# Decoder block on eight cores: the rows of Wo lifted on GpSimd, their grid step taken off as the bias of ScalarE's sums

## What was changed

The rounding is split. `lift_row` only adds the step (add, then times 1.0); the step is taken off by ScalarE, whose sum gets the negated steps `fall_o` as its bias. Two of the eight tiles are lifted on VectorE before its first maximum; six on GpSimd, four of them ahead of its steps and one each in steps 2 and 4. The sums move to two places in the head and to steps 1, 2, 3, 5, 7 and 9. The clearing of the context's tiles moves from step 16 to step 28. The total stays at step 21 and the context at step 23.

```diff
+def lift_row(eng, row, step):
+    return eng.tensor_scalar(row, row, step, 1.0, ALU.add, ALU.mult)
...
-            spacing(dve, ch, step_o[:], pos_o[:], guess[:], psW[:, GUESS_O:GUESS_O + 1], D * P)
+            ch.link(spacing(dve, ch, step_o[:], pos_o[:], guess[:], psW[:, GUESS_O:GUESS_O + 1], D * P))
+            dve.tensor_scalar(keep["fall_o"][:], step_o[:], -1.0, None, ALU.mult)
             queries_low(3)
...
-ROUNDS_FIRST, ROUNDS_EARLY, ROUND_STEPS = 2, 4, (4, 6, 8, 10)
-SUM_STEPS, TOTAL_AT = range(2, 18, 2), 21
+LIFTS_DVE, LIFTS_HEAD, LIFT_STEPS = 2, 6, (2, 4)
+SUM_STEPS, TOTAL_AT = (1, 2, 3, 5, 7, 9), 21
+CLEAR_AT = 28
...
             def sum_wo(j):
-                act.wait_ge(nat_o_round, j + 1)
+                if j < LIFTS_DVE:
+                    act.wait_ge(lifted_dve, j + 1)
+                else:
+                    act.wait_ge(lifted_pool, j - LIFTS_DVE + 1)
                 if j >= 2:
                     act.wait_ge(summed_o, j - 1)
-                act.activation(junk[:, j % 2, :], nat_o[j], ACT.Abs, accum_out=wsum_o[:, 1 + j:2 + j]).then_inc(summed_o, 1)
+                act.activation(junk[:, j % 2, :], nat_o[j], ACT.Abs, bias=fall_o[:, j:j + 1], accum_out=wsum_o[:, 1 + j:2 + j]).then_inc(summed_o, 1)
...
             lay_stack(0, 0)
+            sum_wo(0)
             lay_stack(0, 1)
+            sum_wo(1)
             lay_first_max(0)
...
                 if step in SUM_STEPS:
-                    sum_wo(SUM_STEPS.index(step))
+                    sum_wo(2 + SUM_STEPS.index(step))
...
+            def lift_wo(j):
+                pool.wait_ge(nat_o_in[j], 16)
+                lift_row(pool, nat_o[j], step_o[:, j:j + 1]).then_inc(lifted_pool, 1)
+
             ch = Chain(pool, pool_links)
+            for j in range(LIFTS_DVE, LIFTS_HEAD - 2):
+                lift_wo(j)
+            pool.wait_ge(lifted_pool, LIFTS_HEAD - 2 - LIFTS_DVE)
             pool.memset(st[96:97, 1:, 0, :], 1.0).then_inc(zeroed, 1)
             pool.wait_ge(zeroed, 1)
+            for j in range(LIFTS_HEAD - 2, LIFTS_HEAD):
+                lift_wo(j)
             for step in range(STEPS):
                 h, c = divmod(step, NT)
-                if step == 2 * PER_G:
+                if step == CLEAR_AT:
                     clear_context()
...
+                if step in LIFT_STEPS:
+                    lift_wo(LIFTS_HEAD + LIFT_STEPS.index(step))
...
-            def round_wo(j):
+            def lift_wo(j):
                 dve.wait_ge(nat_o_in[j], 16)
-                round_row(dve, nat_o[j], step_o[:, j:j + 1]).then_inc(nat_o_round, 1)
+                lift_row(dve, nat_o[j], step_o[:, j:j + 1]).then_inc(lifted_dve, 1)
...
-            for j in range(ROUNDS_FIRST):
-                round_wo(j)
-            for w in range(PER_G):
-                maxima(w)
-            for j in range(ROUNDS_FIRST, ROUNDS_EARLY):
-                round_wo(j)
-            for w in range(PER_G, FIRST):
+            for j in range(LIFTS_DVE):
+                lift_wo(j)
+            for w in range(FIRST):
                 maxima(w)
...
-                if step in ROUND_STEPS:
-                    round_wo(ROUNDS_EARLY + ROUND_STEPS.index(step))
```

More of the change, by code:

```diff
@@ L822, in attend_and_finish @@
         wm, wsum_o, nat_o, nat_o_in = keep["wm"], keep["wsum_o"], rows_of_wo(keep), keep["nat_o_in"]
-        step_o = keep["step_o"]
+        step_o, fall_o = keep["step_o"], keep["fall_o"]
         junk = sb("junk", [P, 2, D], BF16)
@@ L921, in attend_and_finish @@
         done = [sem(f"done{i}") for i in range(RAW_RING)]
-        wo_total, nat_o_round, summed_o, wo_scaled = (sem(n) for n in ("wo_total", "nat_o_round", "summed_o", "wo_scaled"))
+        lifted_dve, lifted_pool = sem("lifted_dve"), sem("lifted_pool")
+        wo_total, summed_o, wo_scaled = (sem(n) for n in ("wo_total", "summed_o", "wo_scaled"))
         ctx_in, whole_in, ctx_full = sem("ctx_in"), sem("whole_in"), sem("ctx_full")
@@ L1912, in build @@
             "step_o": sb("step_o", [P, ROWS_O], F32),
+            "fall_o": sb("fall_o", [P, ROWS_O], F32),
             "nat_o_in": [ctx.enter_context(nc.semaphore(f"nat_o_in{j}")) for j in range(ROWS_O)],
```

## What the kernel has to compute

```python
def _weight_quant(w):
    scale = 1.0 / jnp.clip(jnp.mean(jnp.abs(w)), 1e-05, None)
    q = jnp.clip(jnp.round(w * scale), -1.0, 1.0) / scale
    return w + jax.lax.stop_gradient(q - w)

def _bitlinear(x, w):
    return jnp.einsum('...i,oi->...o', _act_quant(x), _weight_quant(w))

...
scores = jnp.einsum('bgrqd,bgkd->bgrqk', qg, k) * scale
attn = jax.nn.softmax(scores, axis=-1)
out = jnp.einsum('bgrqk,bgkd->bgrqd', attn, v)
...
return _bitlinear(out, Wo)

...
x = x + _L0_attn_ref(_layernorm(x, axis=-1), ...)
x = x + _L0_xattn_ref(_layernorm(x, axis=-1), ctx_4096, ctx_4096, ...)
x = x + _L0_ffn_ref(_layernorm(x, axis=-1), ...)
```

## The kernel as it stood

| | before |
|---|---|
| time, median of 3 runs | 252.79 us (252.31 to 252.99) |
| time of the profiled execution | 253.01 us |
| span of its slowest core | 250.7 us |
| busy TensorE / VectorE / ScalarE / GpSimd | 86% / 80% / 59% / 53% |
| chain that ended last | TensorE 41%, VectorE 19%, ScalarE 11% |
| spans of the cores | 246.7 to 250.7 us |
| mean granted TensorE clock of the cores | 0.986 to 0.999 of 2.4 GHz |

### One profiled run, no edit

One profiled execution on the slowest core, in us unless ns is written; L12 is line 12 of the kernel. 1 busy time (PEld: TensorE's weight loads), 2 busy tenths in 40 slices (PEclk: granted clock), 3 DMA queues, 4 the chain that ended last, 5 costly groups with the idle time before them and its releaser, 6 DMA issues.

```text
span 250.7 us, 5554 instructions; the slowest of 8 cores (246.7 to 250.7 us)
## 1 busy us (share of the span) xinstructions
PE 214.6 (86%) x2189; PEld 138.4 (55%) x2189; DVE 201.0 (80%) x394; ACT 148.7 (59%) x243; POOL 133.1 (53%) x178
## 2 busy tenths in 40 slices
PE   5505999998779687989999989889989999999984
PEld 2103757343334345657776657456979975564651
DVE  0799987999897997999987999768986654676764
ACT  2243987663356999958886977746445734333120
POOL 0073735565224898994765699144589849002130
PEclk9999999999998999999999999799999999999999
DMA  5999999500799220225253049591000000000004
GB/s 120 307 326 294 322 310 312 224 0 0 253 212 291 87 86 9 84 86 170 84 139 100 19 91 357 176 329 61 1 3 3 3 0 3 0 0 3 1 0 169
DMA packets 11613, 31.56 MB, mean 126 GB/s; under 512 B 4162, under 2 KB 4546, under 8 KB 10948
## 3 DMA queue, kind: packets, MB, share of 16 engines
q1 hardware_dynamic: 11008, 31.07, 40.1%
q10 hardware_dynamic: 580, 0.14, 0.3%
HBM read 30.14 MB, written 1.05 MB: 124 GB/s over the span
## 4 chain that ended last, share of the span: by engine, by line
PE 41%; DVE 19%; ACT 11%; issue 3%; DVEq 0%; ACTq 0%
PE a_psO L1168 10%; DVE a_nm L1649 5%; PE a_psM L1168 5%; DVE a_lo L1653 4%; ACT a_pt L1409 4%; PE a_psM L1194 3%; PE a_psM L1077 3%; PE a_psS L1105 2%; ACT a_junk L1420 2%; PE a_psC L1168 2%; PE a_psC L1137 2%; DVE Wo L133 2%; PE a_psS L108 2%; ACT wq_hi L1414 1%; PE a_psS L1239 1%
## 5 line engine op out<-in xcount | busy, mean ns | idle before, releaser
L1585 POOL TENSOR_TENSOR a_lo<-a_pt 128x512 f16<-128x512 f32 x40 | 48.4, 1228 | 27.3 <-ACT a_pt L1409 27.2
L1409 ACT ACTIVATE a_pt<-a_psS 128x512 f32<-128x512 f32 x64 | 36.6, 586 | 11.9 <-PE a_psS L1105 11.6
L1649 DVE TENSOR_REDUCE a_nm<-a_psM 128x1 f16<-128x512 f32 x60 | 39.6, 685 | 5.0 <-PE a_psM L1077 4.8
L1105 PE MATMUL a_psS<-a_st 97*128 97x512 f16 x64 | 24.6, 385 | 4.5 <-ACT a_pt L1409 4.4
L1121 PE MATMUL a_psO<-heads,a_pt 128*128 128x32 f16 x256 | 25.3, 177 | 1.2 <-issue 1.2
L1120 PE MATMUL a_psO<-heads,a_pt 128*128 128x33 f16 x256 | 25.5, 178 | 0.3 <-DVE xt L1661 0.3
L1122 PE MATMUL a_psO<-heads,a_lo 128*128 128x33 f16 x256 | 25.3, 177 | 0.0
L1077 PE MATMUL a_psM<-a_st 96*128 96x512 f16 x60 | 22.9, 393 | 2.8 <-DVE a_nm L1649 2.3
L1120 PEld LDWEIGHTS a_psO<-heads,a_pt 128*128 128x128 bf16 x256 | 21.8, 97 | 5.2 <-issue 0.7
L1121 PEld LDWEIGHTS a_psO<-heads,a_pt 128*128 128x128 bf16 x256 | 20.8, 97 | 5.3 <-issue 1.3
L1122 PEld LDWEIGHTS a_psO<-heads,a_lo 128*128 128x128 f16 x256 | 20.6, 96 | 0.0
(11 more groups left out here) (299 smaller groups left out, 666.7 us busy)
## 6 DMA issues: line engine op xcount, KB each, us to landing
p_raw_q<-wqT SPq DMA_DIRECT2D x8, 512.0 KB, 23.0
a_raw<-woT SPq DMA_DIRECT2D x8, 512.0 KB, 3.6
xt<-x SPq DMA_DIRECT2D x4, 512.0 KB, 8.4
Wo<-wo_nat SPq DMA_DIRECT2D x4, 512.0 KB, 21.9
a_raw<-wq SPq DMA_DIRECT2D x4, 512.0 KB, 5.0
a_pt<-wout SPq DMA_DIRECT2D x4, 512.0 KB, 7.1
a_raw<-wout SPq DMA_DIRECT2D x3, 512.0 KB, 10.9
p_nat_k<-wk_nat SPq DMA_DIRECT2D x1, 1024.0 KB, 13.0
```

The lines of the kernel that those rows point to most:

```text
L1105: pe.matmul(psS[step % 2][:], st[0:97, g % ST_RING, 0, c * P:(c + 1) * P], st[0:97, g % ST_RING, 1 + pr, :], start=True, stop=True).then_i ...
L1409: act.activation(pt[:, h % 3, c, :], psS[step % 2][:], ACT.Exp).then_inc(s_free, 1)
L1585: ins = pool.tensor_tensor(lo[:, h % 3, c, :], pt[:, h % 3, c, :], pt_hi[h % 3][:, c, :], ALU.subtract)
L1649: dve.tensor_reduce(nm[:, g % 2, t, pr:pr + 1], bank_of(w)[0][:], AX.X, ALU.max, negate=True).then_inc(m_free, 1)
```

## Expected

It took VectorE at the head, then ScalarE from about 80 to 102 us, to bound the loop's first third. Terms: -1.3 - 3.1 + 0.2 + 0.5 = -3.7 us, 0.5 us taken off that gain: 249.6 us, between 247.8 and 251.9.

## Timing with the edit

The edit cost 2.1% of the run time.

The changed kernel takes 258.66 us (median of 4 runs, 256.31 to 259.47) against 252.89 us for the kernel before in the same comparison: 1.0209 of it, 95% interval 1.0135 to 1.0282. It is slower; whether by 2% or more the interval leaves open. The profiled execution took 258.65 us, with spans of 253.1 to 256.7 us on the cores; their mean granted TensorE clocks are 0.960 to 0.973, before 0.986 to 0.999.

A forecast was written before the change was run, and what follows sets the result against it.

The forecast's parts named there:

- the clearing: Clearing of the context's tiles on GpSimd: said to move to where GpSimd waits, with no term in the sum.
- The rival it named: GpSimd's lifts collide with VectorE's passes, its subtractions lag, TensorE's weighing waits: some 5 us lost, 254 us; slower 0.08.
- The first link: Start of the strongest way to slower: the lifts on GpSimd collide with VectorE's passes; no size of its own.
- The last: End of the strongest way to slower: TensorE's weighing waits as GpSimd's subtractions fall more than a head behind.
- The head: Loop's head, waits through VectorE: maxima some 1.3 us sooner, negation 0.2 us and stretched lifts 0.5 us added.
- stretched by 0.5 us: Before the loop: GpSimd's lifts run beside VectorE's first two and may stretch these by an estimated 0.5 us.
- the next maxima 1.3 us sooner: At the head: without the roundings at 71 us the maxima can start some 1.3 us sooner, not 2.16.
- the two terms: At the head: maxima some 1.3 us sooner, and VectorE's first two lifts stretched by an estimated 0.5 us.
- The negation: On the path before the loop: a new operation, an estimated 0.2 us added.
- The sums: Steps 4 to 16: of seven sums four remain after step 2, two in gaps; three fewer, 3.1 us gained.
- the stretch that ScalarE bounds: About 80 to 102 us: ScalarE has no idle time; each absolute sum holds the next exponential back 1.04 us.

## Looking back

### Why the prediction was wrong

It forecast 249.6 us, a gain of 3 us; the kernel takes 258.66 us, 1.0209 of before (1.0135 to 1.0282). By the starts of the exponentials, one per step of the attention loop, the changed kernel loses 1.5 us up to step 0, gains 1.7 us up to step 24 and 1.2 us more up to step 30, and then loses 7.7 us up to step 40. The prediction has no term for this last and largest part.

**The main cause: the clearing was taken as free, and it is not.** The prediction said that the clearing moves to where GpSimd waits, and gave it no price. It named GpSimd's idle time and not what VectorE does in that stretch. VectorE's first clip of `Wo` stands there, a scalar operation from memory to memory of 0.42 us. Beside the memsets it took 3.89 us, on every core. TensorE waited 2.61 us for VectorE, and then ran at a granted clock of 0.50 for 10 to 14 us. The loop, 1.4 us ahead of before at step 30, was 6.3 us behind at step 40. Clearing at step 16 again, with all else of the change kept, brought 254.2 us, 1.0029 of before, the clip back to 0.42 us and the end of the loop to 0.2 us behind. The larger part of the price is the clock: with TensorE's gap filled by 16 matmuls of no use, the collision and the late VectorE stayed, the clock stayed at 1.00, and the loss from step 30 to step 40 was 2.7 us instead of 7.7 us. That kernel took 252.08 us, 0.9916 of before, though its loop still ended 1.2 us later than before: the rest came from behind the loop, where seven cores fall to half clock before and only one does here.

The trace before already held the sign. Its four roundings on VectorE at the head of the loop are the same operation on tiles of the same size (first row: shortest, median and longest duration in ns, first and last start in us; then two rows of GpSimd: start us, us, what):

```profile
L133 DVE TENSOR_SCALAR Wo<-Wo,step_o x4: 795/1018/1528, 63.4 to 71.7; 128x1024 f32<-128x1024 f32 x4
...
62.72 1.37 POOL L1577 MEMSET a_st<- 1x1536 f16 x1 [2.75 <-POOLq L161]
71.30 1.35 POOL L1585 TENSOR_TENSOR a_lo<-a_pt 128x512 f16<-128x512 f32 x1 [7.21 <-ACT a_pt L1409]
```

Two of them took 0.80 us. The first, at 63.40 us beside GpSimd's memset, took 1.24 us, and the last, at 71.67 us beside its subtraction, 1.53 us.

The Trainium skill, page "SBUF — State Buffer", section "Who interferes with whom", says that VectorE in a two-port mode and GpSimd lock each other out of a shared port pair for a whole instruction, and that a `tensor_scalar` can be in such a mode while a `tensor_reduce` never is. The traces agree: beside memsets the clip went from 0.42 to 3.89 us, while a reduction took 0.69 us. The wait was longer than one instruction: it ended only with the fourth memset, and none takes over 1.80 us; here the measurement counts.

**The rival it named was not the cause.** It priced GpSimd's lifts colliding with VectorE's passes, GpSimd's subtractions falling more than a head behind and TensorE's weighing waiting. The first link held, in the head only (next paragraph). The last did not: in the attention loop of the changed kernel TensorE waits for the maxima, and on no core for GpSimd. The wait for GpSimd shows only with the clearing back at step 16: 0.8 us on seven cores and 1.8 us on one, and, where GpSimd's lifts were also made to wait for VectorE's, 1.8 us on six cores and 0.8 us on two.

**The head was mis-sized, and its clock was left out.** The prediction expected VectorE's first two lifts to be stretched by 0.5 us over the 1.95 us of the old pair, a figure for which it gave no row; they took 2.55 us, 0.6 us more. It expected the next maxima 1.3 us sooner without that stretch. Counted from the first lift, they came 0.7 us sooner than before (9.0 us against 9.7 us) on the two cores that kept the full clock, close to the 0.8 us that the two terms make together, but 0.4 to 0.5 us later on the six cores whose clock fell to half for 3.4 us, which it did not price. The first exponential came 7.2 us behind the first rounding before, and behind the first lift 7.8 us on those two cores and 8.0 to 9.1 us on the six. The negation, estimated at 0.2 us, took 0.17 us. With GpSimd's lifts held until VectorE's two were done (and the clearing at step 16) the pair took 1.42 us, no clock fell in the head, the first exponential came 6.8 us behind the first lift on all eight cores, and the time was 252.92 us against 254.2 us without that wait; this is the kernel with the mended head below.

**The sums: right in place, too large in size.** The prediction counted three sums fewer in the stretch that ScalarE bounds, 3.1 us. From step 10 to step 24 the changed kernel gains 3.4 us on before (from 3.1 us behind to 0.3 us ahead), the kernel with the mended head 4.0 us. But up to step 10 the changed kernel has six sums where the one before has four, and its chain of waits (start us, us, what; L1430 is the sum) runs through those of steps 1 and 2, while the prediction's count begins behind step 2:

```profile
78.26 0.50 ACT a_junk L1430
...
79.97 1.13 ACT a_junk L1430 x2
```

So between steps 0 and 10 the changed kernel loses 1.6 us and the one with the mended head 1.2 us. From step 0 to step 24 the net is 1.7 us gained, 2.8 us with the mended head. A sum also became longer by its bias, 1.13 us from start to the next operation against 1.04 us. In this stretch the clock takes a part too: near 90 us three cores of the changed kernel are at half clock for 3.4 us, one before, seven with the clearing back at step 16 and two with the mended head. Such a core takes 0.6 to 1.1 us longer from step 5 to step 14 than the others of its kernel.

So without the collision the change is worth nothing as it stands (1.0029 of before, 1.0002 to 1.0055, with the clearing at step 16), as the head, and the weighing's wait for GpSimd, give back what the sums bring; with the head mended it is worth 0.3% (0.9967, 0.9937 to 0.9996). What decides whether the clock falls once more right behind the loop (at 155 to 160 us before) stays open. Over all cores of the six traces the part after the last exponential has a median of 94.5 us without such a fall, 96.7 us with 3.4 us of half clock and 97.8 us with 6.8 us.

### What to carry to other kernels

Before moving GpSimd work into its own idle time, read VectorE's rows of that stretch, and compare the shortest and the longest time of one operation in the trace at hand (0.80 and 1.53 us here): a fast memory-to-memory operation of 0.42 us can become 3.89 us beside a run of memsets, and a lift pair 2.55 us instead of 1.42 us. Price a gap of TensorE in two parts, the gap (2.7 us here) and the clock behind it (5.0 us here), and look at the granted clock in the windows behind each new gap. Where a gap can't be avoided, matmuls of no use in its place can save more than the gap itself costs.

### What the runs showed of the hardware

A clip that began during one memset did not get through at the end of that memset: it began at 114.65 us and ended at 118.54 us, behind the fourth of four back-to-back memsets (to 118.25 us), where GpSimd waits for a semaphore. The fifth memset then took 0.29 us, 0.13 us in the kernel before. That the pause let the clip in is read from these times; no run moved the pause. GpSimd's subtractions were milder neighbours: 1.26 us for the same clip.

A subtraction of VectorE with two inputs ran beside a memset at its usual 0.68 us, and a reduction from PSUM at 0.69 us. So beside a memset it is VectorE's operation, not GpSimd's being busy, that makes the collision.

The same wait does not cost every core the clock: with the first clip moved, TensorE waited 1.5 us in all on each of the eight cores, and two of them then fell to half clock for 10.2 us. The Trainium skill, page "TensorE: Matmul & The Clock Gate", section "What's actually happening", says that the slow clock is the default and activity releases it; the traces agree, as filling the gap kept the clock at 1.00 behind it on all eight cores.
